# A decoder of two layers: the first expert stage computed for all experts on all tokens, or for 15 blocks of 128 routed slots

## The chip, the cores and the metric

The kernel runs as one program on the 8 cores of one Trainium2 chip, without any exchange between them. The metric is the device time of the slowest core, in microseconds. The engines are TensorE (PE, matmuls), VectorE (DVE), ScalarE (ACT), GpSimd (POOL) and SyncE (SP, which issues DMAs).

## What is computed

Two decoder layers over x of shape (2, 512, 512), each of them attention, cross attention to a context of (2, 1024, 512), and a mixture of 8 experts with two chosen per token. The stage that matters here is the expert stage of layer 0:

```python
logits = h @ router_weight.T + router_bias
top_vals, top_idx = jax.lax.top_k(logits, 2)
top_w = softmax(top_vals)                        # two weights per token
gate_up = einsum('th,ehj->etj', h, gate_up_proj) + gate_up_proj_bias
gate, up = gate_up[..., ::2], gate_up[..., 1::2]
act = (clip(up, -7, 7) + 1) * min(gate, 7) * sigmoid(1.702 * min(gate, 7))
expert_out = einsum('eti,eih->eth', act, down_proj) + down_proj_bias
out = einsum('te,eth->th', scores, expert_out)   # scores: top_w at the chosen, else 0
```

Each expert has 512 x 1024 weights up and 512 x 512 down. Layer 1's cross attention takes text keys and values from context rows 257 and up (six tiles of 128) and image ones from the rows before.

## The kernel before, in words

**Tiling.** A core has one batch row and one tile of 128 tokens of its own. Layer 0 it computes for all 512 tokens of its batch (NT = 4 tiles), since layer 1's attention needs them as keys; layer 1 it computes for its own tile. Stages in order: A0 (attention), X0 (cross attention), F0 (experts), A1, X1, F1.

**Products.** fp32 values are held as two parts, a high one (rounded to fp32r) and a low one (the rest). `product` (L342-345) makes 12 matmuls for a contraction of 512: high by high, high by low and low by high, for each of 4 blocks of 128.

**Weights.** They come in chunks of 1 MB. `load_chunk` (L299-307) on SyncE loads a chunk into one of two places (RAW), once its former chunk there has been split. `split_hi` (L317-327) casts the high part, `split_lo` (L330-334) subtracts it for the low part; both parts go into one of the weight slots (WR, QS, KS). In F0 the casts are on DVE and the subtractions on POOL, but for the first up chunk of an expert, whose subtraction is on DVE.

**F0 (L1189 on).** Every expert takes all 512 tokens. An expert has chunks a and b (up) and d (down); an up product has the weights as stationary operand and all 512 tokens as moving one, so hidden values come out turned for the down product. For an expert `up` runs 8 products of 12 matmuls and `down` 4. DVE takes gate and up out of PSUM (L1273, L1280) and multiplies (L1289), ACT takes the sigmoid (L1359) and the high part of the hidden values (L1353), POOL multiplies (L1385) and makes the low part (L1380). The down results are scaled by the score and added to X by DVE (L450). The router (`router_pe`, `router_dve`, L1117-1182) runs beneath the products of the first expert; only the scores are needed, from the first `down` on.

**After F0 (L1547-1633).** The text contexts' keys and values for X1 are computed, woven with layer norms of A1; then A1's k and v products start (603 us).

**What sets the order.** Each engine runs its own list, written by hand in functions by engine (`f0_pe`, `f0_dve`, `f0_act`, `f0_pool`, `f0_sp`), and waits on semaphores. SyncE's DMAs are issued in the order written, and a wait there holds all that is behind it; the same goes for POOL.

Of the kernel before, what the change touches and what calls it, by code (L numbers as in the profile page):

```python
# [20 lines left out]
P = 128  # L21
# [6 lines left out]
OWN = NT  # L28
# [19 lines left out]
LOADS = CHUNKS[:CI["F1h0"]]  # L48
LOADS[CI["A1o0"]], LOADS[CI["X1vi"]] = "X1vi", "A1o0"

# [9 lines left out]
def blocks_of(chunk):  # L60
    return 2 if chunk.startswith("F1d") else KB

# [19 lines left out]
def decoder(nc, a, out, counts):  # L82
    with ExitStack() as ctx:
# [25 lines left out]
        ident = sbuf("ident", [P, P])  # L109
        identb = sbuf("identb", [P, P], BF16)  # L110
# [39 lines left out]
        K1A, K1B, Q1S, SPLIT_TILE = QS[:, 0:4, :], QS[0:64, 4:8, :], KS[:, 0:4, :], KS[:, 4:6, :]  # L150
        K2S = [t[0:96, :, :].rearrange("p (i c) n -> p i (c n)", i=4) for t in (QS, KS)]
        Q2S = Q1[0:96, :, :, :].rearrange("p a b n -> p (a b) n")
        V1 = PB[:, 0:2, :].rearrange("p a n -> p (a n)").rearrange("p (t n) -> p t n", t=NT)

# [12 lines left out]

        QD, KD = dram("q0_hl", (2, 512, 512)), dram("k0_hl", (2, 512, 512))
# [61 lines left out]
        F1_FIRST = CI["F1h0"]  # L230
        F1_SLOTS = [F1_FIRST % SLOTS, (F1_FIRST + 1) % SLOTS, SLOTS, SLOTS + 1]
# [7 lines left out]
        def raw_place(chunk):  # L239

            c = CI[chunk]
# [3 lines left out]
            if c < F1_FIRST:  # L245
                n = LOADS.index(chunk)
                return n % 2, RAW[:, n % 2], LOADS[n - 2] if n >= 2 else None
# [5 lines left out]
            side = (F1_FIRST + place) % 2  # L253
            return side, RAW[:, side], f"F1h{before[-1]}" if before else LOADS[place - 2]

        def slot_free(chunk):

            c = CI[chunk]
            if c < F1_FIRST:
                return last_use[CHUNKS[c - SLOTS]] if c >= SLOTS else None  # L260
# [15 lines left out]
        def slot_view(chunk):  # L276
            c = CI[chunk]
            if chunk.startswith("F1d"):
                return (SRC[:, 2:4], Q1[:, :], F1_DOWN[:, :, 0:2], F1_DOWN[:, :, 2:4])[number(chunk) % 4]
            s = c % SLOTS if c < F1_FIRST else F1_SLOTS[number(chunk) % len(F1_SLOTS)]  # L280
# [8 lines left out]

        def hi_sem(chunk):  # L290
            return "w_hi_p" if chunk in ON_POOL else "w_hi"
# [4 lines left out]
        def lo_sem(chunk):  # L296
            on_vector = chunk.startswith(("F0a", "F1d")) or chunk in ("X1k", "X1ki", "X1q")
            return "w_lo_v" if on_vector and chunk not in ON_POOL else "w_lo"

        def load_chunk(sp, chunk):  # L300
            n = blocks_of(chunk)
            place, dst, before = raw_place(chunk)
            if before:

                sp.wait_ge(*when_hi(before))
                sp.wait_ge(*when(lo_sem(before), before))
# [14 lines left out]
        def split_hi(eng, chunk, part=None):  # L321
# [3 lines left out]
            if slot_free(chunk):  # L325
                eng.wait_ge(*filled(slot_free(chunk)))
# [2163 lines left out]
```

## Times and profile before

| | us |
|---|---|
| median of 3 runs (lowest, highest) | 861.22 (857.41, 868.14) |
| the profiled execution | 864.77 |
| its span on the slowest core, and on the fastest | 862.9, 845.2 |
| PE busy | 789.6 (91%) |
| DVE, ACT, POOL busy | 553.9 (64%), 225.8 (26%), 388.4 (45%) |
| DMA | 96.09 MB, mean 111 GB/s |

All rows are of the slowest core, which is core 5. Times of rows are us from the start of its span. In rows of a timeline the columns are start, duration, engine, line and operation, what is written and read, how many instructions are joined, and in brackets how long the engine had stood idle and what released it. A row with xN covers the stretch from the first start to the last end of N instructions.

### The profile page before, as it was taken

What the parts mean: (1) busy time and instruction counts of PE and PEld (TensorE: products, weight loads), DVE (VectorE), ACT (ScalarE), POOL (GpSimd) and SP (SyncE); (2) the same over time, 40 slices, a digit from 0 to 9 for tenths busy, and PEclk for the clock granted to TensorE, in tenths of its full rate; (3) what the DMA queues carried; (4) which work ended last, traced back from release to release, by engine and by line L of the source; (5) the groups of instructions that cost most, each with busy time, mean ns of one, the idle gap of its engine ahead of it and who ended that gap; (6) DMA issues with size and microseconds to landing.
All of it is one profiled execution on the core that took longest, in us unless ns stands there. A gap on an engine that the chain in (4) does not pass through costs nothing.

```text
span 862.9 us, 10106 instructions; the slowest of 8 cores (845.2 to 862.9 us)
## 1 busy us (share of the span) xinstructions
PE 789.6 (91%) x3699; PEld 584.0 (68%) x3699; DVE 553.9 (64%) x771; ACT 225.8 (26%) x440; POOL 388.4 (45%) x229
## 2 busy tenths in 40 slices
PE   7978999999999989899999999999977995999768
PEld 4854445578878868688787787777744472777556
DVE  6873246457387686574563664689956459882996
ACT  1122345612121221120120111213134404662201
POOL 6722203123332384676666865873463015240651
PEclk8986569999999999999999999999978997999979
DMA  6478243102023122222221322234695432812431
GB/s 175 148 231 196 50 123 111 53 25 74 7 91 101 49 99 97 98 97 82 114 84 63 111 85 98 97 123 147 217 244 198 98 71 90 219 61 107 137 122 62
DMA packets 39440, 96.09 MB, mean 111 GB/s; under 512 B 3776, under 2 KB 20800, under 8 KB 32480
## 3 DMA queue, kind: packets, MB, share of 16 engines
q1 hardware_dynamic: 39392, 95.45, 35.7%
q8 instruction: 30, 0.49, 0.2%
q14 instruction: 18, 0.15, 0.0%
HBM read 84.59 MB, written 9.70 MB: 109 GB/s over the span
## 4 chain that ended last, share of the span: by engine, by line
PE 64%; DVE 15%; issue 8%; POOL 5%; DMA 4%; ACT 2%; SPq 1%; DVEq 0%; ACTq 0%; POOLq 0%
PE PSUM L345 39%; PE PSUM L669 5%; PE PSUM L362 3%; PE PSUM L1979 3%; PE PSUM L632 3%; DVE WR L327 2%; PE PSUM L657 2%; DMA RAW<-weights_in 2%; PE PSUM L1718 2%; POOL KS L1380 1%; DVE PB L2068 1%; POOL QS L1380 1%; DMA KS<-k_hl 1%; DVE PB L1289 1%; PE PSUM L205 1%
## 5 line engine op out<-in xcount | busy, mean ns | idle before, releaser
L334 POOL TENSOR_TENSOR WR<-RAW,WR 128x2048 fp32r<-128x2048 f32 (+1 forms) x41 | 163.8, 4002 | 139.6 <-DVE WR L327 139.2
L345 PE MATMUL PSUM<-XT,WR 128*128 128x512 f32 (+2 forms) x1032 | 223.2, 376 | 1.9 <-issue 1.6
L345 PEld LDWEIGHTS PSUM<-XT,WR 128*128 128x128 f32 x1032 | 184.0, 189 | 37.7 <-issue 2.9
L345 PE MATMUL PSUM<-WR,SRC 128*128 128x512 f32 x408 | 100.1, 398 | 3.1 <-DVE WR L334 1.9
L345 PEld LDWEIGHTS PSUM<-WR,SRC 128*128 128x128 f32 x408 | 75.8, 190 | 20.3 <-issue 3.5
L345 PE MATMUL PSUM<-WR,XT 128*128 128x512 f32 (+1 forms) x348 | 78.8, 382 | 0.0
L345 PEld LDWEIGHTS PSUM<-WR,XT 128*128 128x128 f32 x348 | 62.8, 192 | 12.6 <-DVE XT L372 0.4
L327 DVE CAST WR<-RAW 128x2048 fp32r<-128x2048 f32 (+1 forms) x47 | 66.5, 1425 | 6.7 <-DMA RAW<-weights_in 4.6
L714 DVE TENSOR_REDUCE nmx<-PSUM 128x1 f32<-128x384 f32 (+3 forms) x48 | 28.4, 601 | 55.9 <-PE PSUM L634 55.6
L1359 ACT ACTIVATE PB<-PB 128x512 f32<-128x512 f32 x32 | 20.2, 632 | 166.9 <-DVE PB L1273 166.9
L450 DVE SCALAR_TENSOR_TENSOR X<-PSUM,SCR,X 128x512 f32<-128x512 f32 x32 | 24.0, 749 | 60.4 <-PE PSUM L345 60.4
L345 PE MATMUL PSUM<-WR,QS 128*128 128x512 f32 x240 | 57.0, 394 | 2.1 <-POOL QS L1380 2.1
L1385 POOL TENSOR_TENSOR PB<-PB 128x512 f32<-128x512 f32 x32 | 46.7, 1459 | 18.0 <-ACT PB L1359 18.0
L345 PEld LDWEIGHTS PSUM<-WR,QS 128*128 128x128 f32 x240 | 44.5, 188 | 12.8 <-issue 3.8
L424 POOL TENSOR_SCALAR rs<-mv 128x1 f32<-128x1 f32 (+1 forms) x17 | 5.5, 321 | 105.3 <-DVE mv L394 105.2
L669 PE MATMUL PSUM<-PB,VB 128*64 128x512 f32 (+3 forms) x128 | 48.9, 561 | 0.0
L345 PE MATMUL PSUM<-WR,KS 128*128 128x512 f32 x192 | 44.6, 391 | 3.7 <-POOL KS L1380 3.7
L1280 DVE TENSOR_SCALAR PB<-PSUM,small 128x512 f32<-128x512 f32 x32 | 23.9, 748 | 31.9 <-PE PSUM L345 31.9
L345 PEld LDWEIGHTS PSUM<-WR,KS 128*128 128x128 f32 x192 | 35.7, 188 | 12.6 <-issue 5.2
L632 PEld LDWEIGHTS PSUM<-KS,QS 96*128 96x128 f32 x64 | 16.3, 256 | 37.4 <-issue 28.3
L362 PE MATMUL PSUM<-ident,PB 128*128 128x128 f32 x240 | 35.1, 282 | 5.8 <-DVE PB L2068 3.2
L632 PE MATMUL PSUM<-KS,QS 96*128 96x128 f32 (+3 forms) x64 | 29.7, 515 | 8.6 <-DMA KS<-k_hl 7.8
(239 smaller groups left out, 1261.7 us busy)
## 6 DMA issues: line engine op xcount, KB each, us to landing
RAW<-weights_in SPq DMA_DIRECT2D x50, 1024.0 KB, 5.9
CT<-ctxT_in SPq DMA_DIRECT2D x17, 256.0 KB, 4.1
k_hl<-SRC SPq DMA_DIRECT2D x14, 256.0 KB, 4.0
QS<-q_hl SPq DMA_DIRECT2D x24, 128.0 KB, 3.5
KS<-k_hl SPq DMA_DIRECT2D x24, 128.0 KB, 3.6
QS<-k_hl SPq DMA_DIRECT2D x6, 512.0 KB, 6.6
KS<-k_hl SPq DMA_DIRECT2D x6, 512.0 KB, 10.1
VB<-weights_in SPq DMA_DIRECT2D x3, 1024.0 KB, 6.7
```

The lines of the kernel that those rows point to most:

```text
L327: eng.tensor_copy(slot_view(chunk)[:, 0, 0:n, cols], src[:, :, cols]).then_inc(*split_mark(hi_sem(chunk), chunk, part))
L334: eng.tensor_tensor(dst, raw_place(chunk)[1][:, :, cols], hi, ALU.subtract).then_inc(*split_mark(lo_sem(chunk), chunk, part))
L345: ins = pe.matmul(dst, lhs(l, kb), rhs(r, kb), start=first and kb == 0 and n == 0, stop=last and kb == blocks - 1 and n == 2)
L362: ins = pe.transpose(ps[:, g * P:(g + 1) * P], src[:, g * P:(g + 1) * P], ident[:])
L450: ins = v.scalar_tensor_tensor(out=X[:, t, :], in0=ps, scalar=scale, in1=X[:, t, :], op0=ALU.mult, op1=ALU.add)
L632: pe.matmul(ps[:, first:first + n], QS[0:96, slot(x, jj), i * P:n], KS[0:96, slot(x, jj), 0:n], start=True, stop=False)
L669: ins = pe.matmul(bank(key)[64 * jj:64 * jj + 64, kt * P:S], V0[:, kt, 2 * x + jj, :], pb_slot(x, n)[:, score_cols(n, jj)], start=kt == 0, ...
L714: v.tensor_reduce(dst, src, AX.X, ALU.max).then_inc(*frees(key))
L1280: v.tensor_scalar(PB[:, 4 + k, :], bank(("F0", "u", e, m)), cs("ub1", n), -6.0, ALU.add, ALU.max).then_inc(*frees(("F0", "u", e, m)))
L1359: act.activation(PB[:, 2 + n % 2, :], PB[:, n % 2, :], ACT.Sigmoid, scale=1.702).then_inc(*mark("sig", n))
L1385: pool.tensor_tensor(PB[:, 2 + n % 2, :], PB[:, 2 + n % 2, :], PB[:, n % 2, :], ALU.mult).then_inc(*mark("glu", n))
L1979: ins = pe.matmul(bank(key)[32 * i:32 * i + 32, m * P:(m + 1) * P], VB[:, kt + part, h * 32:(h + 1) * 32], PB[:, 4 + h % 2 * 2 + kt // 4, ...
```

## The change

**Blocks.** F0 no longer takes all tokens with all experts. The (token, choice) pairs, 1024 of them, are put into slots in blocks of 128 rows of a DRAM array (`x_slots`, 15 x 128 rows). Block S*e* holds the first 128 slots of expert *e*; seven blocks D0 to D6 hold what is over, and which expert such a block belongs to is known only at run time. The blocks run in the order

```python
BLOCKS = [("S", 0), ("S", 1), ("S", 2), ("D", 0), ("S", 3), ("D", 1), ("S", 4), ("D", 2), ("S", 5), ("D", 3), ("S", 6),
          ("D", 4), ("S", 7), ("D", 5), ("D", 6)]
```

Each has chunks Ba, Bb (up) and Bd (down). In a block the 128 rows of x are the stationary operand and the weights the moving one. The bias comes by a 13th matmul, with a one-hot "chooser".

**Routing** (L1350-1520 of the new kernel). The logits of all four tiles, the top two, a rank of each pair within its expert (matmuls with a triangle of ones), and the row of each pair (`row_of`); then the normed tokens are scattered by eight indirect DMAs on POOL, and the blocks' rows are loaded by SyncE. PE computes X1's six text keys meanwhile, which stood behind F0; the text values stay behind it, so the text context tiles are loaded and split twice. Behind the blocks eight indirect DMAs on POOL gather the outputs for each token, and `combine` adds them with the two weights.

**Places.** Chunks are loaded into four places (RAW and two halves of VB) and split into six slots (WR, QS, KS, SRC). All casts of block chunks are on ACT, the subtractions of Ba and Bb on POOL, of Bd on DVE. Chunks of D blocks come by an indirect DMA on POOL (`pick_chunk`).

The core of the diff, new lines only, with the numbers of the new kernel left out:

```diff
+        def pick_chunk(pool, chunk):
+            i = block_of(chunk)
+            d, part = BLOCKS[i][1], "abd".index(chunk[1])
+            raw_ready(pool, chunk)
+            pool.wait_ge(*when("wrow_of", 0))
+            pool.indirect_dma_start(
+                raw_place(chunk)[1].rearrange("p k n -> p (k n)"), None, a["weights"].rearrange("c p n -> (c p) n"),
+                bass.IndirectOffsetOnAxis(ap=wrow_of[:, d, part:part + 1], axis=0)).then_inc(*mark(raw_sem(chunk), chunk, 16))
...
+        def route_pool(pool):
+            x1_pool_norm(pool, 0)
+            split_lo(pool, "Bb0")
+            x1_pool_norm(pool, 1)
+            pool.wait_ge(*when("slots_zero", 0))
+            pool.wait_ge(*when("row_of", 0))
+            for t in range(NT):
+                for k in range(2):
+                    pool.indirect_dma_start(XS, bass.IndirectOffsetOnAxis(ap=row_of[:, k, t:t + 1], axis=0), PB[:, 4 + t, :],
+                                            None).then_inc(*mark("scattered", (t, k), 16))
+            x1_pool_norm(pool, 2)
+            x1_pool_norm(pool, 3)
+            split_lo(pool, "Ba1")
+            x1_pool_norm(pool, 4)
+            x1_pool_norm(pool, 5)
+        def route_sp(sp):
...
+            load_chunk(sp, "Ba2")
+            x1_sp_store(sp, 2)
+            x_block_in(sp, 0)
+            x_block_in(sp, 1)
...
+            x_turn(0)
+            for i in range(NBLK):
+                up(i)
+                if i + 1 < NBLK:
+                    x_turn(i + 1)
+                if i:
+                    down(i - 1)
...
+                h_turn(i)
+            down(NBLK - 1)
...
+            x_lo(0)
+            for i in range(NBLK):
+                if i:
+                    h_lo(i - 1)
+                gated(i, 0)
+                gated(i, 1)
+                if i + 1 < NBLK:
+                    x_lo(i + 1)
+                split_lo(v, f"Bd{i}")
...
+        def f0_pool(pool):
+            for i in range(NBLK):
+                if dynamic(i + 2):
+                    pick_chunk(pool, f"Bb{i + 2}")
+                if i + 1 < NBLK:
+                    split_lo(pool, f"Bb{i + 1}")
+                if dynamic(i + 1):
+                    pick_chunk(pool, f"Bd{i + 1}")
+                if dynamic(i + 3):
+                    pick_chunk(pool, f"Ba{i + 3}")
+                if i + 2 < NBLK:
+                    split_lo(pool, f"Ba{i + 2}")
+                else:
+                    split_lo(pool, {NBLK - 2: "X1v", NBLK - 1: "A1kv"}[i])
+            combine_pool(pool)
```

**POOL's list within F0.** Before, within one expert (L1385 and L1380 are the hidden values' work, L334 a chunk's low part):

```order
L1385 TENSOR_TENSOR PB<-PB 128x512
L1380 TENSOR_TENSOR QS<-PB,QS 128x512 x2
L334 TENSOR_TENSOR WR<-RAW,WR 128x2048
L1385 TENSOR_TENSOR PB<-PB 128x512
L334 TENSOR_TENSOR WR<-RAW,WR 128x2048
L1385 TENSOR_TENSOR PB<-PB 128x512
L1380 TENSOR_TENSOR KS<-PB,KS 128x512
```

After, over three blocks (L427 is a chunk's low part, L396 an indirect load of a chunk):

```order
L427 TENSOR_TENSOR QS<-VB,QS 128x2048
L396 DMA VB<-weights_in,wrow_of 128x2048 x2
L427 TENSOR_TENSOR SRC<-RAW,SRC 128x2048
L396 DMA RAW<-weights_in,wrow_of 128x2048
L427 TENSOR_TENSOR KS<-RAW,KS 128x2048
L427 TENSOR_TENSOR WR<-VB,WR 128x2048
```

POOL has lost all work on hidden values, and low parts of chunks and their loads fill its list.

**DVE's list in a block.** After, one block (L465 low part of turned tokens, L1617 and L1618 gate and up out of PSUM, L1621 and L1625 their products, which read two tiles in SBUF, L427 the low part of Bd):

```order
L465 TENSOR_TENSOR XT<-PSUM,XT 128x4x128
L1617 TENSOR_SCALAR PB<-PSUM 128x256
L1618 TENSOR_SCALAR PB<-PSUM 128x256
L1621 SCALAR_TENSOR_TENSOR PB<-PB 128x256
L1625 TENSOR_TENSOR PB<-PB 128x256
L1617 TENSOR_SCALAR PB<-PSUM 128x256
L1618 TENSOR_SCALAR PB<-PSUM 128x256
L1621 SCALAR_TENSOR_TENSOR PB<-PB 128x256
L1625 TENSOR_TENSOR PB<-PB 128x256
L465 TENSOR_TENSOR XT<-PSUM,XT 128x4x128
L427 TENSOR_TENSOR WR<-VB,WR 128x2048
```

The casts of chunks, which stood between such operations before, have gone to ACT, and the tiles are 128x256 where they were 128x512.

**PE's list ahead of the first block.** After (L438 are products, WR with SRC a text context's keys, L1831 their bias, L455 turns, router_w logits, L1384 ranks):

```order
L438 MATMUL PSUM<-WR,SRC 128x512 x12
L1831 MATMUL PSUM<-Q1,XT 128x512
L455 MATMUL PSUM<-ident,PB 128x128 x4
L438 MATMUL PSUM<-router_w,XT 128x8 x24
L438 MATMUL PSUM<-WR,SRC 128x512 x12
L1831 MATMUL PSUM<-Q1,XT 128x512
L455 MATMUL PSUM<-ident,PB 128x128 x4
L438 MATMUL PSUM<-router_w,XT 128x8 x24
L438 MATMUL PSUM<-WR,SRC 128x512 x12
L1831 MATMUL PSUM<-Q1,XT 128x512
L1384 MATMUL PSUM<-chosen_b,before_b 128x32
```

Before, the first up products of expert 0 stood here, and the logits behind them.

## Rows read from the trace of the kernel before

**Rows 1.** The page's first line.
```profile
span 862.9 us, 10106 instructions; the slowest of 8 cores (845.2 to 862.9 us)
```

**Rows 2.** Windows: us; busy PE, PEld, DVE, ACT, POOL; granted clock; DMA share; GB/s.
```profile
272.00:568.00 296.00, 284.43 (x1309) 233.09 (x1310) 178.14 (x211) 46.56 (x75) 191.49 (x92) 0.99 0.25 92
568.00:603.00 35.00, 32.46 (x159) 25.98 (x158) 33.38 (x50) 9.72 (x21) 20.42 (x33) 1.00 0.37 111
620.00:640.00 20.00, 12.95 (x59) 9.36 (x57) 14.07 (x23) 4.23 (x10) 8.12 (x8) 0.89 0.93 273
```

**Rows 3.** Timeline of PE: last X0 product, one expert's ups, last down, turn, A1.
```profile
269.00 3.00 PE L345 MATMUL PSUM<-WR,QS 128*128 128x512 f32 x12
...
399.76 21.92 PE L345 MATMUL PSUM<-XT,WR 128*128 128x512 f32 x96
...
556.87 11.16 PE L345 MATMUL PSUM<-WR,KS 128*128 128x512 f32 x48 [0.72 <-POOL KS L1380]
...
584.49 0.60 PE L362 MATMUL PSUM<-ident,PB 128*128 128x128 f32 x4
...
603.18 5.71 PE L345 MATMUL PSUM<-XT,WR 128*128 128x512 f32 x24
```

**Rows 4.** Line L334, low parts of chunks: count, ns least, median, most; forms.
```profile
L334 POOL TENSOR_TENSOR WR<-RAW,WR x41: 1269/4591/5515, 12.7 to 746.3; 128x2048 fp32r<-128x2048 f32 x33, 128x512 fp32r<-128x512 f32 x8
L334 DVE TENSOR_TENSOR WR<-RAW,WR x14: 659/2278/3382, 257.2 to 700.3; 128x2048 fp32r<-128x2048 f32 x10, 128x512 fp32r<-128x512 f32 x4
...
L334 POOL TENSOR_TENSOR SRC<-CT,SRC x1: 2360/2360/2360, 768.0 to 768.0; 128x1024 fp32r<-128x1024 f32 x1
```

**Rows 5.** Timelines of POOL and DVE where both read two SBUF tiles.
```profile
831.53 4.94 POOL L334 TENSOR_TENSOR KS<-RAW,KS 128x2048 fp32r<-128x2048 f32 x1 [3.02 <-DVE KS L327]
...
832.09 5.46 DVE L334 TENSOR_TENSOR SRC<-CT,SRC 128x1024 fp32r<-128x1024 f32 x1
...
302.51 4.58 POOL L334 TENSOR_TENSOR WR<-RAW,WR 128x2048 fp32r<-128x2048 f32 x1
...
302.75 4.40 DVE L1182 TENSOR_TENSOR SCR<-oh 128x32 f32<-128x32 f32 x1
...
248.74 1.28 POOL L1087 TENSOR_TENSOR AO<-AO,PB 128x512 f32<-128x512 f32 x1 [8.68 <-DVE AO L1016]
...
406.07 1.01 DVE L1289 SCALAR_TENSOR_TENSOR PB<-PB 128x512 f32<-128x512 f32 x1
...
406.49 1.74 POOL L1385 TENSOR_TENSOR PB<-PB 128x512 f32<-128x512 f32 x1
```

**Rows 6.** The costliest groups of ACT and DVE: busy us, mean ns, idle before.
```profile
L1353 ACT ACTIVATE KS<-PB 128x512 fp32r<-128x512 f32 x16 | 10.0, 633 | 27.3 <-DVE PB L1289 27.3
...
L2214 DVE TENSOR_TENSOR SRC<-PSUM,SRC 128x256 fp32r<-128x256 f32 x9 | 3.7, 412 | 0.9 <-ACT SRC L2242 0.9
```

**Rows 7.** Windows in which PE stood idle, then worked (columns as in rows 2).
```profile
304.00:308.00 4.00, 0.08 (x2) 0.04 (x1) 3.91 (x4) 0.00 (x0) 3.10 (x1) 0.97 0.00 0
308.00:310.00 2.00, 2.00 (x7) 1.81 (x8) 2.00 (x4) 0.78 (x2) 0.70 (x1) 0.50 0.74 250
310.00:312.00 2.00, 2.00 (x7) 1.56 (x7) 2.00 (x3) 1.11 (x2) 2.00 (x2) 0.70 1.00 418
```

**Rows 8.** Timelines: router's top-two chain on DVE, a layer norm chain on POOL.
```profile
298.41 0.19 DVE L1155 TENSOR_TENSOR LG<-PSUM,small 128x32 f32<-128x32 f32 x1 [3.76 <-PE PSUM L1136]
...
300.26 0.17 DVE L1172 TENSOR_TENSOR tw<-m 128x4 f32<-128x4 f32 x1
...
570.93 0.23 POOL L424 TENSOR_SCALAR rs<-mv 128x2 f32<-128x2 f32 x1 [0.53 <-DVE mv L394]
...
575.40 0.28 POOL L434 TENSOR_SCALAR rs<-rs 128x2 f32<-128x2 f32 x1
```

**Rows 9.** DMAs: SyncE's issue (ns least, median, most), then us to landing.
```profile
L307 SPq DMA_DIRECT2D RAW<-weights_in x50: 327/333/637, 3.0 to 806.7; - x50
...
k_hl<-SRC SPq DMA_DIRECT2D x14, 256.0 KB, 4.0
```

More of the change, by code:

```diff
@@ L61, in blocks_of, with block_of, xrow, dynamic @@
     return 2 if chunk.startswith("F1d") else KB
+def block_of(chunk):
+    return int(chunk[2:]) if chunk[0] == "B" else None
+def xrow(i):
+    kind, n = BLOCKS[i]
+    return P * (n if kind == "S" else NE + n)
+def dynamic(i):
+    return i < NBLK and BLOCKS[i][0] == "D"
 class Counts:
@@ new lines, in biases_pool @@
+        def biases_pool(pool):
+            pool.wait_ge(*when("brow_in", (1, "v_b")))
+            rows = ROW[:, 0:2, :]
+            pool.tensor_copy(BIASR, rows).then_inc(*mark("bias_step", 0))
+            pool.wait_ge(*when("bias_step", 0))
+            for n in range(2):
+                part = slice(32 + 64 * n, 64 + 64 * n)
+                pool.tensor_tensor(BIASR[part], ROW[part, 0:2, :], BIASR[part].bitcast(F32), ALU.subtract).then_inc(
+                    *mark("biasr", n))
+                pool.wait_ge(*when("biasr", n))
@@ L1082, in x0_pool @@
             split_lo(pool, "X0o")
+            split_lo(pool, "Ba0")
             for t in range(NT):
@@ L1099, in x0_sp @@
                 load_context(sp, "X0", c, c)
-            for chunk in ("X0o", "F0a0", "F0b0", "F0d0"):
-                load_chunk(sp, chunk)
-        ROUTERS = {"F0": (0, list(range(NT))), "F1": (1, [OWN])}
+            load_chunk(sp, "X0o")
+            sp.wait_ge(*when("pv", (NX - 1, N0 - 1)))
+            load_chunk(sp, "Ba0")
+            load_chunk(sp, "X1k")
+            for c in range(2):
+                sp.wait_ge(*when("ct_lo", ("X0", NC - 2 + c)))
+                x1_context_in(sp, c)
+            load_chunk(sp, "Bb0")
+            load_chunk(sp, "Ba1")
+            route_sp(sp)
         def router_split(v):
@@ new lines, in route_pe, with logits @@
+        def route_pe(pe):
+            text = lambda c: x1_pe_context(pe, c, "k", LOW + MID)
+            def logits(t):
+                ln_ready(pe, "F0", t)
+                if t == 0:
+                    pe.wait_ge(*when("router_w", 0))
+                    open_bank(pe, ("F0", "lg"), HIGH)
+                return logits_pe(pe, bank(("F0", "lg"))[:, 8 * t:8 * t + 8], t, 0)
+            text(0)
+            ln_turn(pe, "F0", 2, HIGH)
+            logits(0)
+            logits(1)
+            text(1)
+            ln_turn(pe, "F0", 3, HIGH)
+            logits(2)
+            logits(3).then_inc(*fills(("F0", "lg")))
+            text(2)
+            ranks_pe(pe)
+            x1_pe_turn(pe, 0)
+            for c in range(3, TEXT_JOBS):
+                text(c)
+                x1_pe_turn(pe, c - 2)
+            for c in range(TEXT_JOBS - 2, TEXT_JOBS):
+                x1_pe_turn(pe, c)
@@ L2359, in _ @@
             load_chunk(sp, "A0o")
+            biases_sp(sp)
             a0_qkv_sp(sp)
```

958 lines of the change are left out of this document (591 added, 367 removed).

## The prediction

> **What bounds the kernel now.** I read the page first, for the span and for the sizes of the stages, then the busy time by windows, then the timeline of TensorE (PE) to find where the changed stretch begins and ends, then VectorE (DVE) and GpSimd (POOL) inside it, and last the DMA issues. The slowest core takes 862.9 us [rows 1], and its execution 864.77. The routed expert stage of layer 0 is PE-bound: from 272 to 568 us PE is busy 284.4 of 296.0 us at a granted clock of 0.99, while DVE has 178 and POOL 191 [rows 2]. The stretch that the change rewrites begins where the last output product of the cross attention ends (269.00 + 3.00 = 272.0) and ends where the first k/v product of layer 1 starts, 603.18: 331.2 us [rows 3]. The dense stage has 8 x 96 up and 8 x 48 down products; 96 take 21.92 us, so one costs 0.229 us [rows 3]. The text contexts that follow (568 to 603) are PE-bound too, 32.5 busy of 35.0 [rows 2].
>
> **What it removes.** 1152 products at 0.229 = 264 us of PE. **What it puts there.** 15 blocks x 38 (24 up, 2 bias, 12 down) = 570 at 0.229 = 130.5 us, and 30 turns of four transposes at 0.60 [rows 3] = 18 us: 9.9 us of PE per block. So if PE stayed the bound the stage would lose over 110 us. It doesn't stay, since what goes with the weights does not shrink with the tokens: each block needs three weight chunks of its own, so 45 chunks are loaded and split where there were 24.
>
> **The new bound: the port that POOL and DVE share.** A low-part subtraction of a chunk takes POOL 4.59 us and DVE 2.28 (medians) [rows 4]. POOL gets two of the three per block, 9.2 us. I must know whether DVE works beside that. The rows say no where DVE reads two tiles of SBUF: a 128x1024 subtraction that starts 0.56 us behind a POOL one lasts 5.46 us and ends with it, and even a 128x32 add lasts 4.40 beside POOL's 4.58; the other way round POOL's 128x512 multiply, 1.28 alone, takes 1.74 behind DVE's [rows 5]. The Trainium skill says the same in "SBUF — State Buffer", section "SBUF: two separate sides" (an exclusive lock, held for the whole instruction); that hangs on no number here. Operations that read PSUM I take as free of it (0.41 us for 128x256 [rows 6]).
>
> In a block DVE has in its order: turn of the hidden, min/max from PSUM, a two-tile op (L1621), a two-tile op (L1625), the same for the second half, the turn of the next x, the low part of Bd. L1621 and L1625 of one half are linked through ScalarE's sigmoid. POOL has a low part ready nearly always, so after each DVE op that held the port POOL takes it for 4.6 us, and DVE's next two-tile op waits. Two such POOL ops per block: 9.2; between them 4 two-tile ops of 256 columns at 0.4 = 1.6, min/max of the second half 0.8, x turn 0.65 (from .41 for 256 columns, so half as long again), Bd's low part 2.3: **14.6 us for a block**. PE's 9.9 and ScalarE (three chunk casts, each 4 x 0.63 less fixed costs [rows 6], about 1.9, and five smaller ones of 0.4 to 0.65: 8.4) fit under it.
>
> **The picks.** A dynamic block's chunks come by an indirect DMA issued on POOL, ahead of its subtractions. No row has an indirect DMA. Let c be the time that one holds POOL. Nearest rows: SyncE's issue of a plain 1 MB load, 0.33 us [rows 9], below; a whole POOL pass over half a chunk, 2.36 [rows 4], above. I take 1.0, nearer the issue, since no data pass through the engine. A third of the picks (Bd) can ride in a wait. On the chain: six iterations with a pick of Ba, which has DVE's Bd subtraction ahead of it, at 14.6 + c; six with the pick of Bb ahead of the iteration, where the alternation saves 1.6, at 13.0 + c; one with both, 15.0; one with none, 14.6. With c = 1: 93.6 + 84.0 + 15.0 + 14.6 = 207. Four bias additions, 2.7; lead-in of the first block 5.6 and the last block's down, turn and hidden parts 8.4: **224 us** for the blocks.
>
> **The routing, which nothing hides.** Before, routing lay beneath dense products. Now the first up product waits for logits of all four tiles, ranks, eight scatters and one load. In order from 272.0: text context 0, turn and logits (12 us: product 3.0 [rows 3], then context 1's two-tile split behind POOL's 4.6); context 1, turn 3, its parts and logits, 6.3; the top-two chain 2.1 (298.41 to 300.26 before [rows 8], and one op more); context 2's low part, its product and the ranks' matmuls, 4.6; 13 linked small DVE ops at about 0.2, 2.8; eight scatters, 8c = 8; two pool norms and Ba1's low part, 6.4, which DVE's parts of key tile 2 wait for; scores and those parts, 2.7; and, since SyncE has the store of key tile 2 queued ahead of the block's x, the load (4.0, as a 256 KB store takes [rows 9]), the turn, the two parts and what the remaining text contexts put on PE ahead of it, 11. Sum **56 us**. PE has its five text products in it, 12 matmuls and a bias each, which before stood in 568 to 603.
>
> **Behind the blocks.** Last y to its place and stored 0.8 + 4.0 [rows 9], eight gathers 8c = 8, layer norm chains on POOL, 4.75 us each from the first to the last link [rows 8], three in a row 14.2, last norm, turn and parts 3.4: **30.4 us**, against 35.2 now (568.0 to 603.2). The text value products lie inside.
>
> **Sum.** 56 + 224 + 30.4 = 310.4 against 331.2: -20.8. Small terms: Ba0's cast on ScalarE stands ahead of a gate of the cross attention's last tile, +1.9 [rows 6]; 3.9 MB of zeros and the bias rows ahead, +1.0; the image weights load earlier, out of the crowd at 620 to 640 (DMA share 0.93, [rows 2]), -2.0. Together -19.9: 844.9 by the profiled execution, which lies 3.6 above the median of the runs, so **841 us**. Faster or slower by over 2%, about what a measurement of this kernel tells from no change, is under 844.0 or over 878.4.
>
> **How much hangs on c.** Eight scatters, 14 picks on the chain, eight gathers: 30c. At c = 0.33 the sum is 821, at 2.36 it is 882. The Trainium skill ("SBUF — State Buffer", "A bandwidth-pool intuition that's wrong") gives 620 ns for a DMA issued from GpSimd alone and 3100 ns beside a VectorE copy, since its descriptors wait for the shared port. By its first figure, an estimate, the time would be 830; by the second 904. The sum above uses neither.
>
> **Rivals.**
> A. As above, chance 0.45; its own range 820 to 862, from c and from 1 us a block either way.
> B. The alternation is looser: DVE and POOL fill the port without gaps, 9.2 + 1.6 + 2.3 = 13.1 us a block. For it: the next port owner is often already waiting, as in [rows 5]. Against: the sigmoid sits between two DVE ops. 15 x 1.6 = 24 less: 816. If the port hardly bound, PE's 9.9 would give about 770. Chance 0.20.
> C. The other side: an indirect DMA is dear, its 128 or more row descriptors made on POOL, with c = 2.36 or more. 1.36 x 30 = 41: 882. It decides "slower" from c = 2.25 ((878.4 - 841) / 30 + 1). For it: a 128-row transfer is work for the engine that has the fullest list, and DVE's ops can hold it up by the lock. In the skill's rule above it would be c = 3.1. Against: [rows 9] show an issue of 0.33 us on SyncE. Chance 0.13.
> D. The clock. After 3.9 us in which PE was busy 0.08 the granted clock was 0.50, then 0.70 in the two stretches behind [rows 7]. A block of 14.6 us leaves PE 4.7 idle. If that halves its clock for most of the block, 9.9 us become near 18.6 with what waits around them, 4 more each: +57, 898. Against: the idle time is in pieces of 1 to 3 us. Chance 0.10.
> E. The transfers. A block moves 3 MB of weights and 0.5 MB of rows, 3.67 MB; at 273 GB/s [rows 2] that is 13.4 us, at the 418 seen once [rows 7] 8.8. Just under 14.6, but loads wait for a freed place, so part comes late: 860 to 875. The skill's "DMA: Bandwidth & Descriptors", Specifications, puts a core's share of HBM near 358 GB/s, which would be 10.3 us a block. Chance 0.12.
>
> That the change doesn't do what it says can be left out: the order of the instructions shows it.
>
> **Chances and range.** Faster: half of A (0.24), B (0.20), some of C at low c (0.02): 0.46. Within 2%: the other 0.21 of A, 0.09 of E, 0.02 of C and D: 0.32. Slower: 0.22 from C, D and E. Range 806 (B with cheap c) to 884 (C's bound): about one in ten on each side.
>
> **What would show it.** Period of a block 14 to 16 us between up products on PE; DVE's L1621, L1625 and L427 stretched to 4 us beside POOL's L427 at 4.6; POOL's indirect DMAs at about 1 us; first up product 56 us behind the last output product; the k/v product of layer 1 about 21 us earlier; the granted clock above 0.9 in the blocks; DMA in all some 130 MB against 96. A block near 10 us or a routing gap of over 70 us would prove the working wrong.

## The result: slower by 4.4%, and the profile after

The changed kernel takes 900.08 us (median of 10 runs) where the kernel before takes 862.51 (median of 10): the ratio is 1.0436, with a 95% interval of 1.0389 to 1.0483. Forecast were 841 us and a range of 806 to 884. Rivals with the other sign (C, D and E) were named, but none of their mechanisms accounts for what happened. A ratio compares runs in the faster of the chip's two states only, so it can differ a little from the quotient of the medians given with it.

The page after, of its slowest core, which is now core 7:

```profile
span 904.6 us, 9329 instructions; the slowest of 8 cores (879.1 to 904.6 us)
...
PE 722.6 (80%) x3194; PEld 517.0 (57%) x3194; DVE 599.9 (66%) x810; ACT 316.8 (35%) x511; POOL 387.3 (43%) x222
...
PEclk9986675699999776878977988698896998999989
...
DMA packets 54214, 135.21 MB, mean 149 GB/s; under 512 B 6068, under 2 KB 26356, under 8 KB 44568
```

PE's busy time fell by 67 us, where the working had 264 - 148.5 = 115.5: its clock fell as well (the row PEclk, tenths of full speed in 40 slices), and a product at the lower clock is busy for longer. DVE gained 46 us. PE's work went down; the time did not.

The windows of core 7 (columns as in [rows 2]): routing, blocks, the part behind them, the rest of the kernel.

```profile
293.00:366.00 73.00, 40.29 (x173) 32.27 (x171) 30.15 (x76) 17.04 (x30) 23.09 (x25) 0.71 0.35 112
366.00:601.00 235.00, 173.36 (x697) 136.47 (x698) 196.19 (x169) 116.33 (x121) 153.52 (x50) 0.83 0.68 227
601.00:643.00 42.00, 25.34 (x101) 19.24 (x100) 30.44 (x43) 9.98 (x15) 26.99 (x37) 0.90 0.43 138
643.00:905.00 262.00, 217.07 (x1110) 153.53 (x1109) 182.96 (x247) 89.09 (x200) 88.52 (x35) 0.92 0.43 125
```

In the blocks DVE is the engine that is busy most, 196 of 235 us. Its own work is 7.0 us a block (2.28 for Bd, 8 x 0.42, 2 x 0.68), or 105; nearly all of the other 90 us is waiting within instructions. Added up over L1621, L1625 and the low parts of Bd, what these last beyond the 0.43, 0.42 and 2.28 us that they take alone is 92.7 us (median of the cores).

**Where the time went.** Four moments can be read in every core's timeline of PE: the end of the last output product of the cross attention, the end of the first block's first half, the end of the last down product, and the start of layer 1's k/v product. Medians over the 8 cores of the profiled executions:

| stretch, us | before | after | forecast |
|---|---|---|---|
| start to the last output product | 260.0 | 275.6 | +2.9 |
| from there to the k/v product | 331.3 | 349.3 | -20.8 |
| the k/v product to the end | 262.0 | 262.0 | -2.0 |

The second stretch varies little between cores, 331.2 to 331.4 before and 347.1 to 353.5 after. So about 16 us were lost where the change seems to do nothing, and 18 in the stage itself. On core 7 the end of the last output product moved by 31 (262.8 to 293.6); that core sets the time.

**The first stretch.** SyncE issues the write of zeros in the attention of layer 0 (timeline of SyncE; the write landed after 18.6 us), and the score rows of a head pair behind it:

```profile
103.15 0.60 SPq L616 DMA_DIRECT2D x_slots<-MR  x1
107.85 3.40 SPq L765 DMA_DIRECT2D QS<-q_hl  x1
...
114.93 0.66 SPq L774 DMA_DIRECT2D QS<-MR  x1
```

PE then waits for these two rows, a transfer of 8 KB (timeline of PE):

```profile
126.21 0.80 PE L832 MATMUL PSUM<-QS,KS 98*128 98x512 f32 x1 [6.94 <-DMA QS<-MR]
```

All eight cores have such a wait here, of 6.8 to 14.0 us; in the kernel before none has one between 95 and 150 us. In core 7's windows behind it the granted clock is 0.58 from 120 to 135 us and 0.50 from 135 to 165, where the same core had 1.00 in all of them before. On core 0, whose last output product ended 17 us later, it was 0.50 from 120 to 135, 0.68 from 135 to 150 and 1.00 behind that. So the low clock that follows the wait lasted longer on core 7; why it did is open.

**The stage.** PE's timeline on core 7: text context 0's product and context 1's, the first up product, a wait in the second block, the last down product, the k/v product.

```profile
293.40 2.88 PE L438 MATMUL PSUM<-WR,SRC 128*128 128x512 f32 x12
...
304.68 5.49 PE L438 MATMUL PSUM<-WR,SRC 128*128 128x512 f32 x12 [5.16 <-DVE SRC L1106]
...
366.06 5.46 PE L438 MATMUL PSUM<-KS,XT 128*128 128x512 f32 x12 [3.76 <-DVE XT L465]
...
397.54 1.12 PE L455 MATMUL PSUM<-ident,PB 128*128 128x128 f32 x4 [10.29 <-DVE PB L1625]
...
598.40 2.99 PE L438 MATMUL PSUM<-WR,XT 128*128 128x512 f32 x12 [2.48 <-DVE XT L465]
...
642.83 8.17 PE L438 MATMUL PSUM<-XT,QS 128*128 128x512 f32 x24
```

Routing is 366.06 - 293.56 = 72.5 us (forecast 56), the blocks 235.3 (224), the part behind 41.4 (30.4). What releases PE at 397.54 is DVE, and DVE waits beside POOL. Its timeline, and POOL's over the same time:

```profile
387.53 9.49 DVE L1621 SCALAR_TENSOR_TENSOR PB<-PB 128x256 f32<-128x256 f32 x1
397.06 0.43 DVE L1625 TENSOR_TENSOR PB<-PB 128x256 f32<-128x256 f32 x1
```

```profile
381.38 4.63 POOL L427 TENSOR_TENSOR SRC<-RAW,SRC 128x2048 fp32r<-128x2048 f32 x1
386.79 0.96 POOL L396 DMA_INDIRECT RAW<-weights_in,wrow_of  x1 [0.78 <-issue]
387.77 4.52 POOL L427 TENSOR_TENSOR KS<-RAW,KS 128x2048 fp32r<-128x2048 f32 x1
392.23 4.50 POOL L427 TENSOR_TENSOR WR<-VB,WR 128x2048 fp32r<-128x2048 f32 x1
```

An operation of 0.43 us takes 9.49: it starts just before the first of two POOL subtractions (387.77), POOL goes on with the other at once, and DVE's ends 0.29 us behind both. In [rows 5] it was always one POOL operation that it waited for. L1621 lasts over 9 us four times on every core, and the blocks are far from even: from one block to the next DVE's first L1617 comes 8.8 to 23.2 us later on core 7, about 10 and about 20 in turn over much of the stage, 15.6 on the average.

### The profile page after: what moved, and what is told of

The parts are those of the page before. It is cut to its first block, busy times and chain, and to the rows that moved or that the text cites. A ratio compares the mean times of both kernels' runs of the same rounds, so it can differ in the third digit from the quotient of the medians.

```text
span 904.6 us, 9329 instructions; the slowest of 8 cores (879.1 to 904.6 us)
## 1 busy us (share of the span) xinstructions
PE 722.6 (80%) x3194; PEld 517.0 (57%) x3194; DVE 599.9 (66%) x810; ACT 316.8 (35%) x511; POOL 387.3 (43%) x222
## 4 chain that ended last, share of the span: by engine, by line
PE 50%; DVE 24%; issue 8%; DMA 7%; POOL 5%; ACT 3%; SPq 2%; DVEq 0%; ACTq 0%; POOLq 0%
PE PSUM L438 25%; DVE PB L1621 8%; PE PSUM L844 5%; PE PSUM L455 5%; PE PSUM L2374 3%; PE PSUM L807 2%; DMA QS<-MR 2%; PE PSUM L832 2%; DVE WR L420 2%; PE PSUM L2130 2%; DMA RAW<-weights_in 1%; DMA k_hl<-SRC 1%; DMA VB<-weights_in,wrow_of 1%; DVE PB L1625 1%; DVE WR L427 1%
## 5 line engine op out<-in xcount | busy, mean ns | idle before, releaser
L438 PE MATMUL PSUM<-WR,XT 128*128 128x512 f32 x564 | 148.4, 417 | 6.9 <-DVE XT L465 6.0
L427 POOL TENSOR_TENSOR WR<-RAW,WR 128x2048 fp32r<-128x2048 f32 (+1 forms) x28 | 104.4, 3738 | 84.6 <-DVE WR L420 66.4
L438 PE MATMUL PSUM<-WR,SRC 128*128 128x512 f32 x408 | 113.1, 435 | 29.3 <-DVE SRC L1106 29.3
L438 PEld LDWEIGHTS PSUM<-WR,XT 128*128 128x128 f32 x564 | 111.7, 202 | 32.7 <-issue 7.0
L455 PE MATMUL PSUM<-ident,PB 128*128 128x128 f32 x360 | 59.2, 300 | 85.5 <-DVE PB L1625 55.3
L438 PEld LDWEIGHTS PSUM<-WR,SRC 128*128 128x128 f32 x408 | 84.7, 213 | 50.7 <-DVE SRC L1106 31.1
L455 PEld LDWEIGHTS PSUM<-ident,PB 128*128 128x128 f32 x360 | 45.2, 153 | 100.8 <-DVE PB L1625 58.9
L1621 DVE SCALAR_TENSOR_TENSOR PB<-PB 128x256 f32<-128x256 f32 x30 | 91.9, 3064 | 3.5 <-DVE PB L1618 0.5
L982 ACT ACTIVATE PB<-PSUM 128x512 f32<-128x512 f32 (+2 forms) x48 | 24.8, 522 | 63.9 <-PE PSUM L833 63.8
L465 DVE TENSOR_TENSOR XT<-PSUM,XT 128x512 fp32r<-128x512 f32 x49 | 33.4, 685 | 20.6 <-ACT XT L460 20.3
L832 PE MATMUL PSUM<-QS,KS 98*128 98x512 f32 (+3 forms) x64 | 31.3, 521 | 9.7 <-DMA QS<-MR 9.6
L438 PE MATMUL PSUM<-KS,XT 128*128 128x512 f32 x132 | 34.4, 412 | 3.8 <-DVE XT L465 3.8
L427 POOL TENSOR_TENSOR QS<-RAW,QS 128x2048 fp32r<-128x2048 f32 x6 | 28.6, 4775 | 20.3 <-ACT QS L418 17.2
L2374 PE MATMUL PSUM<-PB,VB 128*32 128x128 f32 x288 | 34.4, 274 | 0.0
L427 POOL TENSOR_TENSOR KS<-RAW,KS 128x2048 fp32r<-128x2048 f32 x7 | 32.2, 4595 | 5.0 <-DVE KS L420 4.8
## 6 DMA issues: line engine op xcount, KB each, us to landing
x_slots<-MR SPq DMA_DIRECT2D x1, 3840.0 KB, 18.6
```

The costliest lines, as they stand in the source:

```text
L427: eng.tensor_tensor(dst, raw_place(chunk)[1][:, :, cols], hi, ALU.subtract).then_inc(*split_mark(lo_sem(chunk), chunk, part))
L438: ins = pe.matmul(dst, lhs(l, kb), rhs(r, kb), start=first and kb == 0 and n == 0, stop=last and kb == blocks - 1 and n == 2)
L455: ins = pe.transpose(ps[:, g * P:(g + 1) * P], src[:, g * P:(g + 1) * P], ident[:])
L465: v.tensor_tensor(dst, grid(bank(key)), hi.bitcast(F32), ALU.subtract).then_inc(*frees(key))
L832: pe.matmul(ps[:, cols], KS[0:98, slot(x, jj), k], QS[0:98, slot(x, jj), q], start=True, stop=False)
L982: act.activation(score_rows(n, pb_slot(x, n)), score_rows(n, bank(key)), ACT.Exp, scale=A0_SCALE).then_inc(*frees(key))
```

## The experiments

Each length below is a median over the cores of that run's profile, read as above: routing up to the end of the first block's first half (76.7 us in the changed kernel, 5.5 more than to its start), blocks from there to the last down product (230.1), and the part behind (41.5). Where the stage is unchanged they differ by about 1 us from one run to another, while the time before the stage differs by 10 and more between cores, so a step is best read from its stretch. "VectorE's waits" are the time of L1621, L1625 and the low parts of chunks beyond what they take alone, added up as above (92.7 us in the changed kernel; these lines have other numbers in kernels with more lines).

**1. The write of zeros moved (zeros_late).**

```diff
-                if x == 2:
-                    zero_slots_sp(sp)
...
             load_chunk(sp, "X1k")
+            zero_slots_sp(sp)
```

> The changed kernel with the 3.9 MB write of zeros moved from the attention of layer 0 to the cross attention, behind the load of chunk X1k, where the next transfer is issued 27 us later. Theory (the write holds up the small transfer of the two score rows, PE stands 7 us and its clock stays low longer behind it): the last output product ends 10 to 18 us earlier on every core, and the time falls from 900 to 883 to 890. Rival (the clock of the attention differs from run to run anyway, the write costs about the 1 us forecast): 897 to 902.

887.1 us, ratio 1.0268 (0.9987 to 1.0548). The last output product ends at 259.8 us (275.6 in the changed kernel), as in the kernel before; the stage's stretches stay, and no core's PE waits for score rows between 95 and 150 us any more. The theory holds, and the rest of what was added ahead of the stage costs nothing visible.

**2. The write of zeros alone (before_zero).** The kernel before plus that write, into an array that nothing reads:

```diff
+                if x == 2:
+                    sp.wait_ge(*when("zeros", "zero_row"))
+                    sp.dma_start(XS.rearrange("(b p) n -> p b n", p=P), MR[:, 2, :].unsqueeze(1).broadcast_to([P, 15, D])).then_inc(
+                        *mark("slots_zero", 0, 16))
...
```

> The kernel before, which only in addition writes the 3.9 MB of zeros at the same place in the attention of layer 0 (nothing reads them). Theory: PE stands about 7 us once and then runs at the lower clock for longer; the last output product of the cross attention ends 10 to 18 us later on the median core, the time goes up by the same, to 872 to 880. Rival (the rest of the change, the bias rows and their matmul, delays the first stages): 861 to 864.

879.97 us, ratio 1.0169 (1.0045 to 1.0294). The last output product ends at 273.2 us where it ended at 260.0. PE's wait on core 3:

```profile
122.94 0.79 PE L662 MATMUL PSUM<-QS,KS 98*128 98x512 f32 x1 [10.64 <-DMA QS<-MR]
```

So one transfer that nothing needs for 200 us moves that end by 13 us when it is put in and by 16 when it is moved away.

**3. All low parts of block chunks on VectorE (lo_dve).** POOL keeps Ba0, Bb0 and Ba1.

```diff
+                if i + 1 < NBLK:
+                    split_lo(v, f"Bb{i + 1}")
                 gated(i, 0)
                 gated(i, 1)
...
                 split_lo(v, f"Bd{i}")
+                if i + 2 < NBLK:
+                    split_lo(v, f"Ba{i + 2}")
...
-                if i + 1 < NBLK:
-                    split_lo(pool, f"Bb{i + 1}")
...
-                if i + 2 < NBLK:
-                    split_lo(pool, f"Ba{i + 2}")
-                else:
+                if i + 2 >= NBLK:
```

> The changed kernel with all low parts of block chunks on VectorE (Bb from block 1, Ba from block 2 on), so POOL issues only transfers there. Theory (the port shared with POOL sets the block time, 15.7 us measured): VectorE then has 3 x 2.28 + 8 x 0.42 + 2 x 0.68 = 11.6 us of work per block, the blocks fall from 235 to about 180 us, the time to 845 to 855. Rival E (transfers bind as soon as the port doesn't, 3.67 MB a block at 270 GB/s or so): blocks 200 to 210 us, time 865 to 875, and casts on ScalarE wait for transfers. Rival D (the low clock of PE sets the block): hardly any change, 890 to 900.

860.47 us, ratio 0.9944 (0.9851 to 1.0037). Blocks 188.9 us, 41 less, though DVE got 4.6 us of work more per block; VectorE's waits fell from 92.7 to 2.6 us. The theory of the port holds. Blocks and time were expected at 180 and 845 to 855, though, and the blocks aren't quite VectorE's 11.6 x 15: picks come late now. POOL's timeline on core 7 shows why:

```profile
439.86 0.94 POOL L398 DMA_INDIRECT RAW<-weights_in,wrow_of  x1 [14.49 <-DVE QS L429]
446.14 2.25 POOL L398 DMA_INDIRECT RAW<-weights_in,wrow_of  x1 [5.35 <-DVE WR L429]
448.66 2.54 POOL L398 DMA_INDIRECT VB<-weights_in,wrow_of  x1 [0.27 <-issue]
```

and ScalarE's, which then waits for one:

```profile
461.93 1.92 ACT L420 ACTIVATE QS<-VB 128x2048 fp32r<-128x2048 f32 x1 [5.39 <-DMA VB<-weights_in,wrow_of]
```

A pick can't be issued before its place is free, and the issue takes 2.3 to 2.5 us instead of 0.95 when VectorE is in a subtraction.

**4. Half of it (lo_b_dve).** Only Bb's low parts go to VectorE.

> The changed kernel with the low parts of Bb (from block 1 on) on VectorE, those of Ba left on POOL. Theory (two POOL subtractions in a row keep the port, VectorE's product L1621 waits 9.5 us for both): with one per block the longest wait is 4.6 us; the port is held 4.6 + 2 x 2.3 + 1.6 = 10.8 us a block, blocks 235 to about 180 to 195 us, time 850 to 865. If the port isn't the bound: no change.

873.78 us, ratio 1.0209 (0.9801 to 1.0617), blocks 203.9. At 13.6 us a block it lies above the 10.8 of port time that I had added up, and above the 195 expected; the direction is right, the sum of port times isn't a block time. No L1621 waits for two subtractions any more, and VectorE's waits are 33.5 us, 27.5 of them in low parts of chunks. That is 59 less, and the 14 low parts that VectorE took over are 32 us of work: 27 us less are left of this, and the blocks lost 26.

**5. No picks (static_picks).**

```diff
 def dynamic(i):
-    return i < NBLK and BLOCKS[i][0] == "D"
+    return False
```

> The changed kernel with the chunks of the seven overflow blocks loaded by SyncE from fixed places (expert 0 to 6) instead of picked by indirect transfers on POOL, so the overflow blocks compute with other weights than the routing asks for; everything else as it is. Theory of the prediction (a pick holds POOL 1 us and 14 of them lie on the chain of the port): 14 x 1.2 = 17 us less, 883. Rival C (they are dear, and wait): 40 us less, 860. Rival (they sit in waits of POOL, where they cost nothing): 897 to 902.

What this kernel leaves out is the choice of the overflow blocks' weights. 879.37 us, blocks 203.6: 26.5 less, where 17 were expected. The time in which a pick holds POOL, from the groups of L396 in the changed kernel (counts, ns least, median, most):

```profile
L396 POOL DMA_INDIRECT RAW<-weights_in,wrow_of x11: 936/950/959, 386.8 to 561.1; - x11
L396 POOL DMA_INDIRECT VB<-weights_in,wrow_of x10: 937/950/1057, 380.3 to 580.7; - x10
```

0.95 us each, 20 us for all 21, so the time of the issues doesn't make up the 26.5. VectorE's waits fell by 25.1, to 67.6 us, and no L1621 is longer than 4.9: the waits of over 9 us, for two POOL subtractions in a row, are there only with the picks. So most of what picks cost is time in which VectorE waits for POOL. How a pick brings two subtractions together is open.

**6. Both (lo_dve_static).** Edits 3 and 5.

> The changed kernel with low parts of block chunks on VectorE and the overflow blocks' chunks loaded by SyncE from fixed places (other weights than the routing asks for). POOL does nothing in the blocks. If late picks are what keeps the blocks of the lo_dve kernel at 12.6 us, they fall to VectorE's own 11.6: 175 us for all. If the rate of the transfers is the limit there (272 GB/s and a DMA share of 0.81 in that kernel's blocks), they stay at 185 to 190.

844.01 us in one run. Blocks 172.1 us, 11.5 each: VectorE's own work, with 2.4 us of waits. Its window on core 7:

```profile
366.00:538.00 172.00, 154.50 (x689) 119.87 (x688) 163.94 (x196) 111.43 (x120) 11.13 (x2) 0.98 0.88 304
```

DVE is busy 164 of 172 us and the transfers run at 304 GB/s, where the changed kernel had 227. So the rate of the transfers (rival E) bounds neither.

**7. Down products twice (down_twice).**

```diff
+                product(pe, ps, lambda hl, kb: XT[:, hl, kb, h_cols(i)], w(chunk))
                 product(pe, ps, lambda hl, kb: XT[:, hl, kb, h_cols(i)], w(chunk)).then_inc(*fills(key))
```

> The changed kernel with every down product computed twice into the same bank, 12 matmuls or 2.7 us more of PE per block, in time in which PE waits for VectorE. Theory (the port sets the block): the blocks stay at 230 us within 3, and the granted clock in them rises above 0.83. Rival D (PE at the low clock sets the block): either they get shorter, since PE stays warm, or longer by up to 15 x 2.7 = 40 us.

908.09 us in one run. Blocks 237.7 us: 41 us more of products cost 7.6, and the granted clock in the blocks rose from 0.83 to 0.91 (core 2's window, 366 to 606 us):

```profile
366.00:606.00 240.00, 202.02 (x859) 161.43 (x858) 184.14 (x166) 110.01 (x116) 156.35 (x57) 0.91 0.65 225
```

So PE has room in the blocks, and isn't what sets them: rival D falls in that form. The edit adds work and raises the clock at once, so what the clock alone is worth can't be read from it; that 7.6 us aren't the 3 expected shows that a few products of PE do lie on the chain.

**8. Four edits together (best4).** Edits 1 and 3, then the x blocks first, then a new order behind the blocks:

```diff
             x1_sp_store(sp, 1)
+            x_block_in(sp, 0)
+            x_block_in(sp, 1)
             x1_context_in(sp, 5)
             load_chunk(sp, "Ba2")
             x1_sp_store(sp, 2)
-            x_block_in(sp, 0)
-            x_block_in(sp, 1)
...
-            ln_xn(v, "A1", 0, tiles)
             combine(v, 2)
-            x1_dve_context(v, TEXT_JOBS + 5)
             combine(v, 3)
+            ln_xn(v, "A1", 0, tiles)
+            x1_dve_context(v, TEXT_JOBS + 5)
```

Turn, cast and low part of x block 0 move ahead with it on PE, ScalarE and VectorE, and A1q0's low part goes from POOL to VectorE.

> The changed kernel with four edits: zeros written in the cross attention; the first two x blocks loaded and turned ahead of key tiles 3 to 5 of the text; low parts of block chunks on VectorE; and, behind the blocks, all four combines ahead of the first norm of layer 1, with the low part of A1q0 on VectorE. The stages should add up: 13 us before the stage, 5 us off the routing (the x block waited for a store behind which it stood), 42 us off the blocks, 8 off the part behind (4.5 of POOL's idle time between two norm chains, 4.3 of VectorE's last norm held by POOL's subtraction). 900 - 68 = 832, so faster than the kernel before by 3 to 4%. Rival: the transfers of the zeros, the loads and the stores collide, and the routing keeps its 71 us: 840 to 850.

840.57 us, ratio 0.9713 (0.9584 to 0.9842): this one beats the kernel before, though not surely by 2%, and not by the 68 us expected. Routing 70.8 (6 less: the first up product comes 3.4 us earlier, and the half block ends 3.0 us behind its start instead of 5.5, as it runs at the full clock), blocks 190.7, behind 38.7 (only 3 less, not 8: the norm chains on POOL got closer, but the products of the last text values then stood in front of the last turns).

**9. The routing's port, and its clock (best_lo, best_lo_warm, best_warm).** Bb0's and Ba1's low parts go to VectorE as well; then `keep_warm`, which issues idle matmuls, ahead of text contexts 1 to 4; then that alone.

```diff
             x1_dve_context(v, 3)
+            split_lo(v, "Bb0")
+            split_lo(v, "Ba1")
...
-            split_lo(pool, "Bb0")
...
-            split_lo(pool, "Ba1")
...
+            keep_warm(pe, LOW + MID, 14)
             text(1)
...
+            keep_warm(pe, LOW + MID, 8)
             text(2)
...
+                keep_warm(pe, LOW + MID, {3: 20, 4: 26, 5: 0}[c])
                 text(c)
```

> The kernel of best4 with the low parts of Bb0 and Ba1, too, on VectorE, in the time in which it waits for the scatters, so POOL subtracts nothing between the cross attention and the end of the blocks. Theory (the port costs the routing twice 4.6 us: context 1's cast and context 4's low part stood behind POOL): from the last output product to the first block's first half 70.7 us in best4, here 62 to 65; time 832 to 836. Rival (the scatters and the landings behind them set it): 70 as before.

> The same with idle matmuls on PE (14, 8, 20, 26 of them) ahead of text contexts 1 to 4 in the routing, which compute nothing. Theory (text products at the half clock, 4.7 to 5.5 us where 3.0 at the full one, lie on the chain of the routing): the routing another 3 to 6 us shorter than in best_lo. Rival (they lie beside the scatters, and only the first two could count): 0 to 3 us.

> The kernel of best4 with those idle matmuls alone. If the half clock is worth something in the routing, its 70.7 us fall to 66 to 68; if not, they stay, or grow by idle matmuls that a product waits behind.

Routing 67.7, 67.9 and 70.7 us (best4 70.8). The port was worth 3, not 6 to 9. The idle matmuls gave nothing that stands out, but they lifted the clock only in part: the products of contexts 4 and 5 still took up to 5.5 us on every core, and those of contexts 1 to 3 took 3.0 to 3.1 all three on only two cores of each kernel. On these the first up product came 64.9 and 64.8 us behind the last output product in best_warm, against 66.9 to 69.8 on the cores of best4, but 66.2 and 64.8 in best_lo_warm, against 63.8 to 66.7 in best_lo. So what the full clock would be worth in the routing is open. Times 838.57, 837.92 and 834.58.

**10. One scatter of eight (one_scatter).**

```diff
-            for t in range(NT):
-                for k in range(2):
+            for t in (NT - 1,):
+                for k in (1,):
                     pool.indirect_dma_start(XS, bass.IndirectOffsetOnAxis(ap=row_of[:, k, t:t + 1], axis=0), PB[:, 4 + t, :],
```

> The changed kernel with one of the eight scatters left (tile 3, second choice), so that the blocks compute mostly on zeros; everything else, gathers too, as it is. The other seven held POOL from 325.7 to 337.3 us in the changed kernel's profile, 1.2 us each and 2.5 more once. Theory (they stand in front of the pool norms, which the keys and the first x block wait for): the routing falls by 9 to 12 us. Rival (the text contexts' loads and products, in series, set it): 0 to 3 us.

What this kernel leaves out is seven eighths of the scattered rows. Routing 72.1, 4.6 less. Neither theory has it right: of the 11.6 us that seven scatters hold POOL, more than half lay beside something else that had to be waited for.

**11. Context loads ahead of key stores (ctx_first), and in the best version (best_ctx).**

```diff
-            x1_sp_store(sp, 0)
             x1_context_in(sp, 4)
+            x1_sp_store(sp, 0)
+            x1_context_in(sp, 5)
             x1_sp_store(sp, 1)
-            x1_context_in(sp, 5)
```

> The changed kernel with SyncE's loads of text contexts 4 and 5 ahead of the stores of key tiles 0 and 1, where they stood behind; nothing else moves. Theory (what the working of the routing left out is the series of text tiles: a context's load stands behind a key store, which stands behind VectorE, then load, cast, low part, product, 8 to 16 us a tile): ScalarE's wait for context 4 (11.5 us) falls to under 3, the stretch from the last output product to the first block's first half from 76.6 us to 68 to 72. Rival (scatters, the load of the x block behind them, and the last key stores set it): 75 to 77.

> The kernel of best_lo with the same order of loads. Both theories as above; routing 67.6 us in best_lo, here 60 to 64 by the theory, and the time 832 to 836; by the rival 67 and 838.

Routing 77.2 in ctx_first (910.02 us in one run), as before, though the edit did what it should: ScalarE's waits for the two loads, 11.34 and 9.00 us on core 3 of the changed kernel, are gone there. The theory of a series of text tiles fell. best_ctx has 67.4, the same as best_lo, and takes 828.08 us, ratio 0.9639 (0.9539 to 0.9738). That it is 10 us below best_lo isn't shown to be this edit's doing: the stage's stretches moved by at most 1.3 us, while the last output product, which the edit doesn't touch, ended 5 us earlier; stages ahead of it differ by as much between cores and runs.

## Why the prediction was wrong, point by point

By its own sign, a routing gap of over 70 us, the working is wrong: the gap is 72.5.

**The bound in the blocks: right; the price of the picks: wrong by 23.** The port was named, and experiments 3 to 6 show it: VectorE's waits of 92.7 us go with POOL's subtractions, and blocks of 15.3 us fall to 11.5 without POOL beside them. Two sizes in the sum were off, and pull apart. "14.6 us for a block" was the alternation without picks; for the 14 steps from one block to the next that is 204.4 us, and core 7 of static_picks takes 192.4, or 13.7 each. With picks "93.6 + 84.0 + 15.0 + 14.6 = 207" was forecast for the same 14 steps, and the changed kernel takes 218.0. So the sum let the picks cost 2.8 us, since it put 14c for them and took 1.6 off seven steps, "where the alternation saves 1.6"; they cost 25.6. That saving is the step that failed: in the trace VectorE doesn't gain beside a pick, it waits more. The order of events was not the even alternation either: four times on each core DVE waits for two POOL operations in a row. All in all the blocks took 235.3 us where 224 were forecast, 11 more. A reading of [rows 5] was a little off as well: the 128x1024 subtraction doesn't end with POOL's, but 1.1 us behind it (837.55 and 836.47), so it waits and then still has its own work to do.

**The transfers on POOL: c was right, the gap missing.** c = 1.0 stands against 0.95 measured for picks and 0.96 for scatters. Timeline of POOL, first, second and last scatter, and first and last gather:

```profile
325.70 1.24 POOL L1487 DMA_INDIRECT x_slots<-PB,row_of  x1 [12.65 <-DVE row_of L1421]
327.21 0.96 POOL L1487 DMA_INDIRECT x_slots<-PB,row_of  x1 [0.26 <-issue]
...
337.34 0.97 POOL L1487 DMA_INDIRECT x_slots<-PB,row_of  x1 [2.53 <-issue]
...
604.43 0.96 POOL L1670 DMA_INDIRECT PB<-y_slots,row_of  x1 [2.55 <-DMA y_slots<-AO]
...
613.81 0.95 POOL L1670 DMA_INDIRECT AO<-y_slots,row_of  x1 [0.27 <-issue]
```

Eight take 12.6 and 10.3 us, where "8c = 8" stood: 0.27 us lies between two of them, and once 2.53. Rival C, c of 2.25 or more, did not happen: slower came by another way.

**"Sum 56 us" for the routing: wrong by 16.5.** Against its terms, on core 7: 12 became 11.1; 6.3 became 9.3, for the text product ran at half the clock (5.49 us against 2.88, above); the top-two chain 2.1 and 2.2; 4.6 became 5.9, for the same reason; the linked small operations 2.8 and 2.7; the scatters 8 and 13.5, with 0.9 ahead of the first; norms and Ba1 6.4 and 6.3; "scores and those parts, 2.7" became 8.4; "the turn, the two parts", 11, became 13. The largest misses are the scatters and key tile 2's parts, which had to wait for a turn on PE behind text context 4. SyncE's rows show what that held up:

```profile
353.09 0.91 SPq L1939 DMA_DIRECT2D k_hl<-SRC  x2
354.04 1.22 SPq L1534 DMA_DIRECT2D PB<-x_slots  x2
```

The scatters had all been issued by 338.3, the x blocks are asked for at 354.0. The prediction saw that store stand ahead and priced it at 2.7. Undoing it brought the first up product 3.4 us forward, the port 3 more, and seven scatters less gave 4.6 by themselves; what the half clock costs, which lengthens rows, is open, since the idle matmuls lifted it only in part. Of the 15 to 16 us, what the rest waits for is left open too: each of the parallel series (text contexts, scatters, x load, key stores) takes over when another is shortened.

**"Small terms: ... 3.9 MB of zeros and the bias rows ahead, +1.0": wrong by 12 to 15, on core 7 by more.** The term has no working in the prediction, and it leaves out who else had to use the queues in those 19 us: a transfer of 8 KB on which PE hangs. Experiments 1 and 2 show it from both sides. It isn't what turns "faster" into "slower" by itself: with the write moved the kernel still takes 887.1 us.

**"30.4 us" behind the blocks: wrong by 11.** Store and landing 3.0 (4.8 forecast), gathers 10.4 (8). The three norm chains took 19.7 (14.2), since POOL stood idle for 4.45 us between the first and the second, for statistics that DVE made only after a norm which waited for the first chain; and the last norm took 8.3 (3.4), with the port again (timelines of POOL, then of DVE):

```profile
619.71 0.24 POOL L527 TENSOR_SCALAR rs<-rs 128x1 f32<-128x1 f32 x1
624.39 0.58 POOL L517 TENSOR_SCALAR rs<-mv 128x2 f32<-128x2 f32 x1 [4.45 <-DVE mv L487]
...
634.58 4.54 POOL L427 TENSOR_TENSOR KS<-RAW,KS 128x2048 fp32r<-128x2048 f32 x1
```

```profile
634.53 4.86 DVE L494 TENSOR_SCALAR PB<-X,mv,rs 128x512 f32<-128x512 f32 x1 [0.97 <-POOL rs L527]
```

**The image weights' 2.0 us: not there.** From the k/v product to the end both kernels take 262.0 us.

Together: 12.7 + 39 + 2.0 = 54 us more than forecast; -20 + 54 = +34 is what the median core shows. The medians of the runs, which go by the slowest core, differ by 37.6 (900.08 - 862.51); the longer time that slow cores spend at the low clock would account for the rest, but that isn't shown.

**The other rivals.** B (816) needed the port without gaps, 13.1 us a block; the 13.7 us without picks lie between it and A's 14.6. D: the clock did fall, to 0.83 in the blocks and 0.71 in the routing, where "above 0.9 in the blocks" was expected, but experiment 7 shows that PE has room in the blocks; in the routing its price is open. E: 304 GB/s in experiment 6 clears it.

## What to carry to other kernels

Routing the tokens cuts TensorE's work, but every block still has to have its weights loaded and split; count per block what does not shrink, and which other engine has to wait while it runs. A bulk transfer that nobody waits for still has a place: look for the small transfer that will be queued behind it, and put it where the next 20 us have none. And where two engines hold each other up, try giving the contended work to one of them, even if it then has more to do: 4.6 us a block more for VectorE made the blocks 2.7 us shorter each.

## What was not expected of the hardware

Two POOL operations in a row can hold up one VectorE operation (9.49 us for one of 0.43), where the rows of the trace before showed only single ones. It happened four times on every core, and not at all once the picks were gone. In the other direction an indirect transfer's issue on POOL, 0.95 us by itself, takes 2.3 to 2.5 beside VectorE's subtractions (rows of experiment 3). The Trainium skill, "SBUF — State Buffer", section "A bandwidth-pool intuition that's wrong", tells of such a wait beside a VectorE copy: the transfer waits for descriptors until VectorE lets go of the port. The runs agree with it in kind, here beside a subtraction. Its figures, 0.62 us alone and 3.1 beside a copy, are for the transfer; what was measured here is the issue on POOL, 0.95 us and up to 2.54. Last, VectorE's norm L494, which reads one tile of SBUF (and a mean and a scale per partition) and takes 0.55 us alone, lasted 4.86 beside POOL's subtraction, so it isn't only operations with two tiles in SBUF that wait.
